# Two attention blocks: the last softmax product of the second block on VectorE instead of GpSimd

### What is the reference?

```python
def _L1_conv_ref(x, gn1_w, gn1_b, w_qkv, w_out, b_out, gn2_w, gn2_b):
    xn = group_norm(x, gn1_w, gn1_b)                 # 8 groups
    qkv = jnp.einsum('bchw,oc->bohw', xn, w_qkv)
    q, k, v = jnp.split(qkv, 3, axis=1)
    q = jax.nn.softmax(q.reshape(b, HEADS, head_dim, n), axis=-1)   # over positions
    k = jax.nn.softmax(k.reshape(b, HEADS, head_dim, n), axis=-2)   # over a head's 32 channels
    v = v.reshape(b, HEADS, head_dim, n)
    ctx = jnp.einsum('bhdn,bhen->bhde', k, v)
    out = jnp.einsum('bhde,bhdn->bhen', ctx, q)
    out = jnp.einsum('bchw,oc->bohw', out.reshape(b, c, h, w), w_out) + b_out[None, :, None, None]
    return x + group_norm(out, gn2_w, gn2_b)
```

### Which lines change?

The last of the six units is multiplied by its reciprocals on VectorE, directly after the reciprocals are made, and before the two low parts of q's second channel half. GpSimd multiplies the first five. VectorE waits until GpSimd has counted its five, so that the semaphore `k1_ready` still counts the units in order.

```diff
@@ VectorE @@
             n_low(0)
             k1_total(last)
             k1_reciprocal(last)
+            g, t, n = UNITS[last]
+            dve.wait_ge(k1_rsum_ready, last + 1)
+            dve.wait_ge(k1_ready, last)
+            dve.tensor_tensor(heads(k1[:, g, t:t + n, :]), heads(k1_exp[:, g, t:t + n, :]),
+                              k1_rsum[:, g, t:t + n, :].unsqueeze(3).broadcast_to([P, n, HB, D]), ALU.mult).then_inc(k1_ready, 1)
             for j in range(NJ):
                 q1_low(1, j)
             n_low(1)
@@ GpSimd @@
-            for u, (g, t, n) in enumerate(UNITS):
+            for u, (g, t, n) in enumerate(UNITS[:-1]):
                 pool.wait_ge(k1_rsum_ready, u + 1)
                 pool.tensor_tensor(by_head(k1[:, g, t:t + n, :]), by_head(k1_exp[:, g, t:t + n, :]),
                                    k1_rsum[:, g, t:t + n, :].unsqueeze(3).broadcast_to([P, n, HB, D]), ALU.mult).then_inc(k1_ready, 1)
```

### What did one profiled run look like?

One profiled execution on the slowest core, in us unless ns is written; L12 is line 12 of the kernel. 1 busy time (PEld: TensorE's weight loads), 2 busy tenths in 40 slices (PEclk: granted clock), 3 DMA queues, 4 the chain that ended last, 5 costly groups with the idle time before them and its releaser, 6 DMA issues.

```text
span 76.0 us, 1642 instructions; the slowest of 8 cores (73.7 to 76.0 us)
## 1 busy us (share of the span) xinstructions
PE 62.5 (82%) x649; PEld 52.7 (69%) x649; DVE 46.3 (61%) x123; ACT 32.9 (43%) x64; POOL 24.7 (33%) x45
## 2 busy tenths in 40 slices
PE   0797199999999988999999999999999889963000
PEld 0774187996999858787887998999995546852000
DVE  0194398266953331756797276998998952898700
ACT  3450080040997502743183061299975412074900
POOL 6462033387000790000306100009974530023600
PEclk9999857999999999999999999999999999999555
DMA  0939998100000000000000000000000000000294
GB/s 10 274 61 176 341 423 328 49 0 0 9 0 0 0 9 0 0 9 0 4 0 0 0 0 0 0 0 0 0 9 4 0 9 0 0 0 0 82 305 165
DMA packets 2167, 4.30 MB, mean 57 GB/s; under 512 B 368, under 2 KB 368, under 8 KB 2160
## 3 DMA queue, kind: packets, MB, share of 16 engines
q1 hardware_dynamic: 1872, 3.93, 16.2%
q10 hardware_dynamic: 288, 0.27, 1.4%
HBM read 3.15 MB, written 1.05 MB: 55 GB/s over the span
## 4 chain that ended last, share of the span: by engine, by line
PE 69%; DMA 9%; DVE 9%; ACT 3%; issue 2%; POOL 1%; SPq 1%; DVEq 0%
PE psum L472 16%; PE psum L251 9%; DMA w<-w_kv 9%; PE psum L414 8%; PE psum L298 8%; PE psum L364 4%; DVE gn_raw L577 3%; PE psum L390 3%; PE psum L371 3%; PE psum L448 2%; PE psum L461 2%; PE psum L326 2%; PE psum L493 2%; PE psum L453 1%; POOL k L1055 1%
## 5 line engine op out<-in xcount | busy, mean ns | idle before, releaser
L1004 POOL TENSOR_TENSOR gn_rstd<-gn_var,half_neg 128x1 f32<-128x1 f32 x6 | 3.3, 554 | 21.2 <-DVE gn_var L599 21.2
L472 PE MATMUL psum<-w_hi,yn_hi 128*128 128x256 f32 x32 | 9.4, 294 | 0.0
L472 PE MATMUL psum<-w_hi,yn_lo 128*128 128x256 f32 x32 | 9.0, 282 | 0.0
L472 PE MATMUL psum<-w_lo,yn_hi 128*128 128x256 f32 x32 | 9.0, 281 | 0.0
L472 PEld LDWEIGHTS psum<-w_hi,yn_hi 128*128 128x128 f32 x32 | 6.0, 188 | 0.2
L472 PEld LDWEIGHTS psum<-w_lo,yn_hi 128*128 128x128 f32 x32 | 6.1, 190 | 0.0
L577 DVE BATCH_NORM_STATS2 gn_raw<-psum 128x6 f32<-128x512 f32 x7 | 4.9, 698 | 1.8 <-PE psum L414 1.0
L472 PEld LDWEIGHTS psum<-w_hi,yn_lo 128*128 128x128 f32 x32 | 6.0, 188 | 0.0
L1055 POOL TENSOR_TENSOR k<-k_exp,k_rsum 128x256 f32<-128x256 f32 (+1 forms) x6 | 4.9, 818 | 2.6 <-DVE k_rsum L772 2.5
L1041 POOL TENSOR_TENSOR w_lo<-w,w_hi 128x768 fp32r<-128x768 f32 x2 | 3.6, 1814 | 6.3 <-ACT w_hi L879 6.3
L856 ACT ACTIVATE w_hi<-w,gn_scale 128x256 fp32r<-128x256 f32 x3 | 1.4, 504 | 8.9 <-DVE gn_scale L614 8.9
(11 more groups left out here) (157 smaller groups left out, 177.9 us busy)
## 6 DMA issues: line engine op xcount, KB each, us to landing
xs<-x SPq DMA_DIRECT2D x4, 256.0 KB, 5.4
w<-w_qkv SPq DMA_DIRECT2D x1, 768.0 KB, 8.4
out<-result SPq DMA_DIRECT2D x3, 256.0 KB, 2.7
w<-w_kv SPq DMA_DIRECT2D x2, 256.0 KB, 7.5
w0q<-w_q SPq DMA_DIRECT2D x1, 256.0 KB, 8.0
p<-w_proj SPq DMA_DIRECT2D x1, 256.0 KB, 8.2
wo<-w_out SPq DMA_DIRECT2D x1, 256.0 KB, 8.3
out<-result ACTq DMA_DIRECT2D x1, 256.0 KB, 2.9
```

The source lines that it names most:

```text
L472: mm = pe.matmul(kv_bank(g, t), lhsT=y_part[:, c, tile(t)], rhs=w_part[:, c, g * KV:(g + 1) * KV], start=c == 0 and t % 2 == 0 and y_part ...
L1004: pool.tensor_tensor(gn_rstd[:, s, c:c + 1], gn_var[:, s, c:c + 1], half_neg[:, :], ALU.pow).then_inc(gn_rstd_ready[s][c], 1)
```

### How fast was the old version?

| | |
|---|---|
| time, median of 3 runs | 78.02 us (77.33 to 78.39) |
| the profiled execution's own time | 77.84 us |
| its span, slowest core (core 4) | 76.0 us |
| spans of the 8 cores | 73.7 to 76.0 us |
| mean granted TensorE clock, cores | 0.941 to 0.973 |
| busy: PE, DVE, ACT, POOL | 62.5, 46.3, 32.9, 24.7 us |
| chain that ended last: PE, DMA, DVE, ACT, POOL | 69%, 9%, 9%, 3%, 1% |

### What was expected?

The prediction took TensorE's wait for GpSimd's last product as the bound, with TensorE's own work limiting the gain to 0.44 us: 78.02 - 0.44 = 77.6 us, range 77.0 to 78.2.

### Faster or slower?

Faster: a run takes 0.63% less time than it did.

| | before | after |
|---|---|---|
| median time | 77.84 us (76.99 to 80.09, 22 runs) | 77.11 us (76.55 to 78.54, 22 runs) |
| ratio | | 0.9937, 95% interval 0.9913 to 0.9961 |
| profiled execution: its time, its span, its slowest core | 77.84, 76.0 us, core 4 | 76.91, 75.2 us, core 3 |
| spans of the 8 cores | 73.7 to 76.0 us | 72.7 to 75.2 us |

The ratio is worth 0.49 us of 77.84, with an interval of 0.30 to 0.68. The forecast was 0.44.

A forecast was written before the change was run, and what follows sets the result against it.

The forecast's parts named there:

- The sum: Hand-over to TensorE: VectorE's product 0.41 us, 32 small matmuls 0.39; next wide matmul at 61.33 instead of 61.77, 0.44 us gained.
- Less than the product's own lead: At TensorE's small matmuls: product 0.58 us earlier, but only 0.44 us gained, as TensorE's own work becomes the limit.
- Hidden work: VectorE's low parts, behind 0.41 us of added product, end by 62.3, before its next work at 63.20; added time hidden.
- The way to the other side: Rival: VectorE's product takes 0.96 us, slow low parts become the last wait; gain lost, 0.3 us added, 78.3 us; no chance given.
- GpSimd's 0.96 us: GpSimd's multiplication of the last unit, 60.41 to 61.37, which the change takes off GpSimd along with the hop to it.

### Why was the prediction right?

**The main cause.** TensorE waited for one product, and it no longer does. Before, the last of the six products of k's exponentials and reciprocals came from GpSimd 0.95 us after it started. TensorE waited for it between the small matmuls that contract k with v, and needed 0.83 us from their start to the next wide matmul, 128x512, of the output (60.94 to 61.77). After, the product is ready 0.15 us before TensorE reaches the small matmuls (60.54 against 60.69), and the same matmuls take 0.39 us. The difference is 0.44 us, and the stretch of the second block from the start of ScalarE's first `n_hi` (high part of context times output weights) to the start of VectorE's last addition fell from 12.88 to 12.44 us, within 0.01 us on all eight cores. The time fell by 0.49 us (0.30 to 0.68).

That the time met the forecast so closely is partly luck. Without the last product the stretch was 12.44 to 12.46 us too, yet that kernel took 0.26% less time than the one before; with VectorE's subtractions for the low parts of q done twice, at the same stretch, it was 1.2% less in one comparison and 1.1% in another, where the changed kernel had 0.6% twice. Some of these intervals don't meet, so they leave out something that differs between programs. The time shows that the change is a gain; its size is shown by the stretch.

**The sum.** The prediction took the length of VectorE's product from a subtraction of the same shape, 0.41 us; it took 0.43. It took the length of a group of 32 small matmuls from one earlier in the stage, 0.39 us; it took 0.39. It forecast a gain of 0.44 us and 77.6 us; measured 77.11 us against 77.84 of the kernel before in the same comparison. The forecast had started from 78.02 us, 0.18 above that base; the rest of the distance from 77.6 to 77.11 isn't explained by the traces and lies within the spread of the times (76.55 to 78.54).

**Less than the product's own lead.** The prediction said that the product would come 0.58 us earlier and that only 0.44 would count, since TensorE's own work takes over as the limit. Counted from TensorE's first wide matmul of the output, the product ended at 2.14 us before (61.37 - 59.23) and ends at 1.57 us after (60.54 - 58.97), 0.57 earlier. With the product left out altogether the stretch stayed at 12.44 to 12.46 us: beyond 0.44 there was nothing to win here.

**Hidden work.** The prediction said that VectorE's two subtractions for the low parts of q (`q_lo`), moved behind the product, would still end before VectorE's next work. They end at 61.73, and that work starts at 62.95. With these subtractions done twice, 1.3 us more, the stretch was still 12.43 to 12.46 us.

**The way to the other side.** The prediction's rival had the product on VectorE as slow as on GpSimd, and the low parts slow behind it. Both were quicker instead, 0.43 us and 1.28 for the two. The 0.3 us that it added for late low parts doesn't follow from its own rows: they would have ended near 60.38 + 0.96 + 1.66 = 63.0, which is 4.3 us after the start of the first `n_hi` at 58.70. With these subtractions done twice they ended 4.5 us after it (63.56 - 59.06) and cost the stretch nothing. By these numbers the rival would have lost the gain and no more. The place did matter: with the product on VectorE but behind the low parts, TensorE waited 0.68 us for it, the stretch grew to 13.34 us, and the kernel was slower than before by 0.8% (0.5 to 1.1%).

**What the prediction didn't see.** It took GpSimd's 0.96 us as that engine's price. Most of the excess was made by the two engines working at once. GpSimd's two products before it, same shape, took 0.62 us each; the last one started while VectorE was subtracting the low parts, and took 0.95. VectorE's two subtractions took 0.64 and 1.10 us, and 0.68 each in the changed kernel, where GpSimd had nothing beside them. With the product left on GpSimd and the low parts made to wait for it, the product took 0.62 us and the stretch 12.54 us: 0.34 of the 0.44 us came back without moving the product at all. The remaining 0.10 us came with the move: 0.43 us on VectorE against 0.62 on GpSimd alone. So the edit does two things, and the larger is that VectorE's subtraction, with both inputs in SBUF, no longer runs beside GpSimd's product. Beside `n_lo`, a VectorE operation that reads one of its two tiles from PSUM, a product of GpSimd kept its 0.62 us.

The order of the overlap fits engines that take turns, not ones that share. VectorE's first subtraction, 60.24 to 60.88, took 0.64 us, as it did with the product behind both subtractions and GpSimd idle, although 0.47 us of it lay beside the product. GpSimd's product, shown from 60.41, ended at 61.36, 0.62 us after 60.74. VectorE's second subtraction, shown from 60.80, ended at 61.90, 0.54 us after the product's end. The Trainium skill, page "SBUF — State Buffer", section "SBUF: two separate sides", says of the port pair that VectorE and GpSimd share that it is an exclusive lock, not a bandwidth split, held for a whole instruction, and that a VectorE operation with two SBUF inputs takes it against a GpSimd operation that reads SBUF. By that rule whichever instruction comes second waits for the one ahead of it, and this trace agrees in the order: 0.95 against 0.62 us on GpSimd, 1.10 against 0.68 on VectorE. It doesn't agree to the last tenth: each of the two ended 0.14 us sooner than it would have if it had begun only at the shown end of the one before. No run here looked at the port itself.

### What carries over to other kernels?

When an instruction on the critical hand-over is longer than its equals, look at what the other engine ran beside it before putting it down to its own engine: here 0.33 us of 0.95 were the neighbour's. Put the work that TensorE waits for first in its engine's order, and the work with idle time behind it second; the same move with the order turned round lost 0.46 us where this one won 0.44. And for an effect of half a per cent on eight cores read a stretch with both ends inside the stage, which here agreed to 0.02 us on every core, while the starts of the stage were 2.4 us apart.

### What did the runs show of the hardware?

A GpSimd product of 128x256 and VectorE subtractions of 128x512, both with all inputs in SBUF, lengthened each other: 0.62 to 0.95 us on GpSimd, and 1.28 to 1.66 us for the two on VectorE. Of VectorE's two only the second was longer, 1.10 us; the first, which had started ahead of the product, took 0.64. The sum of both engines' losses, 0.71 us, went away both when the subtractions waited for the product and when VectorE made the product itself. A product beside a VectorE operation of 128x256 with one tile from PSUM stayed at 0.62 us. The same product took 0.43 us on VectorE and 0.62 us on an undisturbed GpSimd.
